# Convolution attention: queries and keys from one product of 128 rows, and four moves between partitions, from the third batch on

## What was changed

The first two batches are computed as before. From the third on (`APART = 2`), a new block of weights `q.T, k.T` gives queries on partitions 0 to 63 and keys on 64 to 127 in one product for each half of the columns. A batch then has four items, which stand in steps 1, 2, 4 and 6 (values in 4 and 6). ScalarE writes the high part of all 128 rows into `q_high`, VectorE the low part into `q_low`. SyncE then issues four moves from SBUF to SBUF: the keys' high and low parts from the upper halves of `q_high` and `q_low` into `k`, and, when both have landed, the queries' parts from the lower halves into the upper ones. TensorE waits for the last two ahead of the batch's first scores. The packed weights grow from 515 to 644 columns.

```diff
--- before.py
+++ after.py
@@ -131,10 +131,10 @@
     lag = 2
     with ExitStack() as ctx:
         t = ClearedTools(nc, ctx)
-        packed = t.sbuf("conv_packed", [P, 4 * C + 3])
-        wT = [packed[:, P * i:P * i + P] for i in range(3)]
-        bv = packed[:, 3 * C:4 * C]
-        bq, bk, gamma = (packed[:, 4 * C + i:4 * C + i + 1] for i in range(3))
+        packed = t.sbuf("conv_packed", [P, 5 * C + 4])
+        wT = [packed[:, P * i:P * i + P] for i in range(4)]
+        bv = packed[:, 4 * C:5 * C]
+        bq, bk, bqk, gamma = (packed[:, 5 * C + i:5 * C + i + 1] for i in range(4))
         q_high = [t.sbuf(f"q_high{i}", [P, N], F32R) for i in range(2)]
         q_low = [t.sbuf(f"q_low{i}", [P, N], F32R) for i in range(2)]
         k = [t.sbuf(f"k{i}", [P, N], F32R) for i in range(2)]
@@ -154,6 +154,8 @@
         proj_ready = t.sem("proj_ready")
         qk_high = t.sem("qk_high")
         qk_ready = t.sem("qk_ready")
+        moved = t.sem("k_moved")
+        doubled = t.sem("q_doubled")
         v_taken = t.sem("v_taken")
         score_ready = t.sem("score_ready")
         max_ready = t.sem("max_ready")
@@ -166,6 +168,25 @@
         zeros = t.sbuf("zeros", [P, 8 * C])
         zeroed = t.sem("zeroed")
         cleared = t.sem("cleared")
+        APART = 2
+        PLACES = {6: (1, 2, 3, 4, 5, 6), 4: (1, 2, 4, 6)}
+
+        def items_of(b):
+
+            return 6 if b < APART else 4
+
+        def pairs_of(b):
+
+            return items_of(b) - 2
+
+        def given_until(b, items):
+
+            return sum(items_of(i) for i in range(b)) + items
+
+        def taken_until(b, items):
+
+            return sum(pairs_of(i) for i in range(b)) + items
+
         block = ctx.enter_context(nc.Block())
 
         @block.sync
@@ -174,6 +195,15 @@
             sp.dma_start(packed[:, :], ins["conv_packed"]).then_inc(weights_loaded, 16)
             for b in range(1, B):
                 sp.dma_start(feats[:, b, :], x[b]).then_inc(x_loaded[b], 16)
+            low, high = slice(0, CQ), slice(CQ, P)
+            for b in range(APART, B):
+                sp.wait_ge(qk_ready, taken_until(b, 2))
+                sp.dma_start(k[b % 2][low, :].bitcast(F32), q_high[b % 2][high, :].bitcast(F32)).then_inc(moved, 16)
+                sp.dma_start(k[b % 2][high, :].bitcast(F32), q_low[b % 2][high, :].bitcast(F32)).then_inc(moved, 16)
+                sp.wait_ge(moved, 32 * (b + 1 - APART))
+                sp.dma_start(q_high[b % 2][high, :].bitcast(F32), q_high[b % 2][low, :].bitcast(F32)).then_inc(doubled, 16)
+                sp.dma_start(q_low[b % 2][high, :].bitcast(F32), q_low[b % 2][low, :].bitcast(F32)).then_inc(doubled, 16)
+            sp.wait_ge(doubled, 32 * (B - APART))
 
         @block.gpsimd
         def _(pool):
@@ -202,15 +232,15 @@
                     if b > 0:
                         pe.wait_ge(v_taken, b * 2 - 1 + item)
                 else:
-                    pe.wait_ge(qk_ready, b * 4 + item - 1)
+                    pe.wait_ge(qk_ready, taken_until(b, item - 1))
                 bank = proj[item % 2]
-                if item < 4:
-                    w = wT[item // 2]
+                if item < pairs_of(b):
+                    w = wT[item // 2 if b < APART else 3]
                     pe.matmul(bank[:, :], w[:, :], feats[:, b, HALF * (item % 2):HALF * (item % 2) + HALF],
                               start=True, stop=True).then_inc(proj_ready, 1)
                 else:
                     for j in range(4):
-                        at = P * (4 * (item - 4) + j)
+                        at = P * (4 * (item - pairs_of(b)) + j)
                         done = pe.matmul(bank[:, P * j:P * j + P], feats[:, b, at:at + P], wT[2][:, :],
                                          start=True, stop=True)
                     done.then_inc(proj_ready, 1)
@@ -218,7 +248,9 @@
             def scores(b, n):
                 s = b * NT + n
                 if n == 0:
-                    pe.wait_ge(qk_ready, b * 4 + 4)
+                    pe.wait_ge(qk_ready, taken_until(b, pairs_of(b)))
+                    if b >= APART:
+                        pe.wait_ge(doubled, 32 * (b + 1 - APART))
                 if s >= 2:
                     pe.wait_ge(exp_done, s - 1)
                 for h in range(2):
@@ -244,8 +276,8 @@
                 b, n = s // NT, s % NT
                 if s < TT:
                     scores(b, n)
-                    if 1 <= n <= 6 and b + 1 < B:
-                        project(b + 1, n - 1)
+                    if b + 1 < B and n in PLACES[items_of(b + 1)]:
+                        project(b + 1, PLACES[items_of(b + 1)].index(n))
                 if s >= lag:
                     attend((s - lag) // NT, (s - lag) % NT)
 
@@ -254,15 +286,17 @@
             dve.wait_ge(weights_loaded, 16)
 
             def take_values(b, h):
-                dve.wait_ge(proj_ready, b * 6 + 5 + h)
+                dve.wait_ge(proj_ready, given_until(b, pairs_of(b) + 1 + h))
                 dve.tensor_tensor(v[b % 2][:, 4 * h:4 * h + 4, :],
                                   proj[h][:, :].rearrange("p (a c) -> p a c", a=4),
                                   bv[:, :].unsqueeze(1).to_broadcast([P, 4, C]), ALU.add).then_inc(v_taken, 1)
 
             def take_low(b, item):
-                dve.wait_ge(qk_high, b * 4 + item + 1)
+                dve.wait_ge(qk_high, taken_until(b, item + 1))
                 at = slice(HALF * (item % 2), HALF * (item % 2) + HALF)
-                if item < 2:
+                if b >= APART:
+                    high, low, rows, bias = q_high[b % 2], q_low[b % 2], slice(0, P), bqk
+                elif item < 2:
                     high, low, rows, bias = q_high[b % 2], q_low[b % 2], slice(0, P), bq
                 else:
                     high, low, rows, bias = k[b % 2], k[b % 2], slice(CQ, P), bk
@@ -271,10 +305,10 @@
                                          ).then_inc(qk_ready, 1)
 
             def take_item(b, item):
-                if item < 4:
+                if item < pairs_of(b):
                     take_low(b, item)
                 else:
-                    take_values(b, item - 4)
+                    take_values(b, item - pairs_of(b))
 
             def row_max(s):
                 dve.wait_ge(score_ready, s + 1)
@@ -312,8 +346,8 @@
                 row_max(s)
                 if s >= 1:
                     scale_values(s - 1)
-                if 2 <= n <= 7 and b + 1 < B:
-                    take_item(b + 1, n - 2)
+                if b + 1 < B and n - 1 in PLACES[items_of(b + 1)]:
+                    take_item(b + 1, PLACES[items_of(b + 1)].index(n - 1))
                 if n in (3, 4) and b > 0:
                     measure(b - 1, n - 3)
             scale_values(TT - 1)
@@ -326,9 +360,9 @@
             act.wait_ge(weights_loaded, 16)
 
             def take_projection(b, item):
-                into, bias = ((q_high, bq), (k, bk))[item // 2]
+                into, bias = ((q_high, bq), (k, bk))[item // 2] if b < APART else (q_high, bqk)
                 at = slice(HALF * (item % 2), HALF * (item % 2) + HALF)
-                act.wait_ge(proj_ready, b * 6 + item + 1)
+                act.wait_ge(proj_ready, given_until(b, item + 1))
                 act.activation(into[b % 2][:, at], proj[item % 2][:, :], ACT.Identity,
                                bias=bias[:, 0:1]).then_inc(qk_high, 1)
 
@@ -343,8 +377,8 @@
                 take_projection(0, item)
             for s in range(TT):
                 b, n = s // NT, s % NT
-                if 2 <= n <= 5 and b + 1 < B:
-                    take_projection(b + 1, n - 2)
+                if b + 1 < B and n - 1 in PLACES[items_of(b + 1)][:pairs_of(b + 1)]:
+                    take_projection(b + 1, PLACES[items_of(b + 1)].index(n - 1))
                 exponent(s)
 
 
@@ -2575,8 +2609,9 @@
     q, k, v = (given["L0_conv_W" + x] for x in "qkv")
     column = lambda x: x.reshape(-1, 1)
     arrays["conv_packed"] = np.concatenate(
-        [q.T, q.T, k.T, k.T, v.T, np.broadcast_to(given["L0_conv_bv"], (P, C)),
+        [q.T, q.T, k.T, k.T, v.T, q.T, k.T, np.broadcast_to(given["L0_conv_bv"], (P, C)),
          column(np.tile(given["L0_conv_bq"], 2)), column(np.tile(given["L0_conv_bk"], 2)),
+         column(np.concatenate([given["L0_conv_bq"], given["L0_conv_bk"]])),
          np.broadcast_to(given["L0_conv_gamma"], (P, 1))], axis=1)
     kind = Expert("silu", 341)
     up = np.stack([given["L3_ffn_w1"], given["L3_ffn_w3"]], axis=1)
```

## What the kernel has to compute

```python
def _L0_conv_ref(x, Wq, bq, Wk, bk, Wv, bv, gamma):
    C = 128
    CQ = C // 2
    B, Ch, H, W = x.shape
    N = H * W
    xf = x.reshape(B, Ch, N)
    q = jnp.einsum('oc,bcn->bon', Wq, xf) + bq[None, :, None]
    k = jnp.einsum('oc,bcn->bon', Wk, xf) + bk[None, :, None]
    v = jnp.einsum('oc,bcn->bon', Wv, xf) + bv[None, :, None]
    scores = jnp.einsum('bcm,bcn->bmn', q, k)
    attn = jax.nn.softmax(scores, axis=1)
    out = jnp.einsum('bcn,bmn->bcm', v, attn)
    return gamma * out.reshape(B, Ch, H, W) + x
...
```

## Where the time went without the edit

| what | value |
|---|---|
| time, median of 3 runs | 1437.9 us (1436.93 to 1439.31) |
| the profiled execution's own time, and its span | 1436.42 us, 1434.7 us |
| TensorE matmul busy | 1192.1 us (83%) |
| VectorE busy | 919.6 us (64%) |
| ScalarE busy | 561.0 us (39%) |
| GpSimd busy | 590.4 us (41%) |
| mean granted TensorE clock | 0.873 of full speed |
| convolution attention | about the first 226 us of the span |

### Its profile

The page is one execution under the profiler, slowest core; times in us unless marked ns, Lnnn a source line. Parts: engine busy times, 40 slices in busy tenths (PEclk is TensorE's granted clock), DMA queues, the critical chain, the costliest instruction groups (busy, mean ns, idle before and its releaser), DMA issues. The chain is left out here.

```text
span 1434.7 us, 31184 instructions
## 1 busy us (share of the span) xinstructions
PE 1192.1 (83%) x11614; PEld 1030.4 (72%) x11614; DVE 919.6 (64%) x2231; ACT 561.0 (39%) x1293; POOL 590.4 (41%) x651
## 2 busy tenths in 40 slices
PE   7999998888482999999996663858489999999960
PEld 4555557677472999999994543635489999999960
DVE  4777775578661754466642876575638777788862
ACT  3444442146360655555554531533233332332310
POOL 5000002000336767757304772067300774577675
PEclk9999999899655999999997885669559999999985
DMA  8600000000402334434324110011002333334343
GB/s 321 283 0 1 0 1 9 1 1 1 141 21 69 115 119 129 123 113 119 100 64 165 51 45 2 1 47 53 26 30 67 119 112 103 104 109 117 106 133 104
DMA packets 87095, 115.66 MB, mean 81 GB/s; under 512 B 18371, under 2 KB 71142, under 8 KB 86694
## 3 DMA queue, kind: packets, MB, share of 16 engines
q1 hardware_dynamic: 65990, 62.92, 14.0%
q0 software_dynamic: 20960, 50.76, 10.9%
HBM read 53.19 MB, written 60.42 MB: 79 GB/s over the span
## 5 line engine op out<-in xcount | busy, mean ns | idle before, releaser
L1419 POOL DMA_INDIRECT sorted_rows<-s_normed,s_places x128 | 135.7, 1060 | 179.3 <-DVE s_places L1365 138.7
L1496 POOL DMA_INDIRECT gx_fetch<-sorted_results,g_places x128 | 132.6, 1036 | 129.4 <-DMA sorted_results<-gx_yq 66.5
L1496 POOL DMA_INDIRECT sx_fetch<-sorted_results,s_places x128 | 137.4, 1073 | 84.7 <-issue 32.8
L1579 PE MATMUL g_bank<-weights,gx_hT 128*128 x1360 | 165.7, 275 | 0.0
L1419 POOL DMA_INDIRECT sorted_rows<-g_normed,g_places x128 | 131.6, 1028 | 67.7 <-issue 36.3
L1579 PEld LDWEIGHTS g_bank<-weights,gx_hT 128*128 128x128 f32 x1360 | 158.4, 192 | 0.5 <-issue 0.5
L1542 PE MATMUL s_bank<-sx_xT_high,sx_w_now 128*128 128x256 f32 (+1 forms) x510 | 151.8, 298 | 1.1 <-DVE sx_hT L1654 0.6
L1544 PE MATMUL s_bank<-sx_xT_high,sx_w_now 128*128 128x256 f32 (+1 forms) x510 | 144.1, 283 | 0.0
L1543 PE MATMUL s_bank<-sx_xT_low,sx_w_now 128*128 128x256 f32 (+1 forms) x510 | 143.9, 282 | 0.0
L1607 ACT ACTIVATE gx_hT<-g_bank,gx_b_now 128x256 f32<-128x256 f32 x340 | 133.0, 482 | 3.0 <-PE g_bank L1579 3.0
L1579 PE MATMUL s_bank<-weights,sx_hT 128*128 (+1 forms) x1020 | 129.7, 276 | 2.9 <-DVE sx_yq L1665 1.4
(11 more groups left out here) (423 smaller groups left out, 2729.5 us busy)
## 6 DMA issues: line engine op xcount, KB each, us to landing
sorted_rows<-zeros POOLq DMA_DIRECT2D x29, 512.0 KB, 15.5
gx_xq<-sorted_rows SPq DMA_DIRECT2D x85, 128.0 KB, 2.0
sorted_results<-gx_yq SPq DMA_DIRECT2D x85, 128.0 KB, 1.9
sx_xq<-sorted_rows SPq DMA_DIRECT2D x85, 128.0 KB, 2.1
sorted_results<-sx_yq SPq DMA_DIRECT2D x85, 128.0 KB, 2.0
feats<-in_x SPq DMA_DIRECT2D x8, 512.0 KB, 7.0
out<-tokens SPq DMA_DIRECT2D x16, 256.0 KB, 4.0
s_raw<-in_silu_up SPq DMA_DIRECT2D x1, 2736.0 KB, 9.9
```

The costliest lines, as they stand in the source:

```text
L1419: pool.indirect_dma_start(out=sorted_rows[g], out_offset=bass.IndirectOffsetOnAxis(ap=places[:, at, r:r + 1], axis=0), in_=normed[:, at, : ...
L1496: pool.indirect_dma_start(out=fetch[n % 2][:, i, r, :], out_offset=None, in_=self.sorted_results[g], in_offset=bass.IndirectOffsetOnAxis(a ...
L1579: done = pe.matmul(down[u % 2][:, P * k:P * k + C], hT[u % 2][0:width, i, P * k:P * k + P], self.w_down[0:width, bass.ds(e, 1), i, :].rear ...
```

## Expected

TensorE was taken to bound the kernel where the change acts, busy all 40 us of each stretch from 60 to 140 us. 1437.9 - 10.3 (twelve items) + 0.2 (wider weights) = 1427.8 us; predicted 1428, range 1424 to 1434.

## Measured

| | before | after |
|---|---|---|
| time, median | 1434.3 us (1427.14 to 1439.31, 9 runs) | 1426.97 us (1424.02 to 1430.69, 9 runs) |
| profiled execution, its span | 1436.42 us, 1434.7 us | 1429.6 us, 1427.9 us |

What follows compares the result with a forecast made beforehand.

Steps and rivals of the forecast that it cites:

- The mechanism: Convolution attention: TensorE bounds it, so twelve fp32 items removed, 0.86 us each, save 10.3 us, all on the path.
- The step with an item that the prediction set beside the plain one: Kernel before: step with one item took 3.55 us from 139.49, against 2.64 us for a step without a projection.
- the 0.43 us between weight loads: Inside a run of fp32 products, weight loads stand 0.43 us apart, so an item of two records costs 0.86 us.
- the place of the first move: Third batch: first move falls from 60 us on, with queues all but empty (DMA share 0.02 and 0.00).
- The size of the moves: Each batch from the third: two rounds need about 8.6 us, at 4.3 us each, of 10.7 us available.
- the strongest way to a slower kernel: Moves land late: two rounds need 14 us, 20 us lost over six batches, time 1448 us; slower 0.04.
- The wider load: Start of kernel: packed weights grow by 64 KB, costing 0.2 us.

## Afterwards

### Why the prediction was right, and where a step of it failed

**The mechanism holds.** It was forecast that TensorE bounds the convolution attention, so that each of the 12 fp32 products taken from it (two in each of six batches) is worth its own time, 0.86 us. The time of a batch (from its first row maximum on VectorE to the next batch's) fell from 26.35 to 24.66 us, 0.85 us a product. With the products put back on TensorE alone, their results unread, and all else of the change kept, it was 26.37 us again and the kernel took 1436.32 us against 1426.97, 9.4 us more. The products' own time on TensorE is the main cause of the gain, and that run excludes the lighter VectorE and ScalarE as its source. With the products put back in the last three batches alone, those batches took 26.36 us and the two ahead of them 24.67. (The step with an item that the prediction set beside the plain one holds an item of the values, eight products of 128 columns, and not one of queries or keys; the 0.86 us rests on the 0.43 us between weight loads.)

**The time came out closer than the gain.** 1427.8 us were forecast and 1426.97 measured, but the forecast took 10.1 us from 1437.9, the median of three executions. Over nine executions the kernel before had 1434.3, and the gain was 6.3 us (3.7 to 9.0). So the hit to within 1 us is luck, and the gain of 10.1 us lies outside the measured interval.

**The step that failed is the place of the first move.** The prediction had the first move fall after 60 us, with empty queues. It was issued at 55.0 us, while GpSimd's zero fills, which it had issued from 16 to 34 us for a later stage, still ran (DMA share 1.03 from 50 to 60 us). The trace of the kernel before could have shown it: the third batch's scores began there at 66.62 us, the prediction had the first move issued 10.7 us ahead of such scores, so at about 56, and the window there reads 0.99 in the column of the DMA share:

```profile
50.00:60.00 10.00, 10.00 (x37) 5.92 (x36) 8.03 (x14) 5.27 (x10) 0.00 (x0) 1.00 0.99 404
```

The first round of moves landed at 63.1 us in place of about 59, the second at 67.1, and the third batch began its scores at 67.2 us, where the kernel before began them at 66.6. So of six batches' savings the first bought nothing: five periods of 1.69 us are 8.45 us, less 0.3 us that this batch came later (1.0 in a second profile). The attention's last row maximum came 8.2 us earlier in one profile and 7.5 in the other (218.67 us before; 210.49 and 211.19 after), where 10.1 us were forecast. Starting the packed product one batch earlier, wholly among the fills, agrees: its two rounds took 10.9 and some 9.8 us, TensorE stood for 8.9 us, the attention took 200.3 us from its first row maximum to its last against 200.8 before, and the one execution 1436.9 us. No run took the fills away, so their part is read from these times and not from their absence.

The late moves are not the whole of the missing time in these two profiles. From the first row maximum to the last the attention took 191.4 and 192.5 us against 200.8, so 9.4 and 8.4 us less, where 12 products are worth 10.2: the waits of 0.5 and 1.6 us took 0.8 and 1.8. The rest is a later start, by 1.2 and 0.9 us (first row maximum at 19.05 and 18.73 us against 17.83), which stays open (see the end). A prompt start would not have brought it back: in all five traces whose first moves are those of the third batch, these were issued between 52.8 and 55.0 us and the first round landed between 63.1 and 63.8. With half of the products put back the attention began at 17.49, TensorE waited 3.1 us, and the third batch's scores began at 68.3 us, later still.

The Trainium skill, "DMA: Bandwidth & Descriptors", "Issuing engines are not separate DMA queues", says that transfers started by SyncE and GpSimd run on the same 16 DMA engines and interleave. The traces agree: SyncE's round of moves took 8.1 us under GpSimd's fills and 4.2 us without.

**The size of the moves was right.** Two rounds were put at 8.6 us against 10.7 us available. From the fourth batch on they took about 8.3 us (issued at 80.38, last landing 88.65) of 11.2 us (the next scores began at 91.57). That TensorE would wait if they were slower, the strongest way to a slower kernel, is real: with each round done twice it waited 35.2 us in six batches and the kernel took 1473.23 us. In the changed kernel it happened in one batch of six.

**The wider load** (0.2 us forecast, for 64 KB more of weights) does not show: alone in the kernel before it took 1434.08 us, with the first product at 6.74 us against 7.07.

**Between 7.5 or 8.2 us in the attention and 6.3 us (3.7 to 9.0) in the whole no difference is shown.** The stages behind vary by more from one execution to the next. From the last row maximum to the end of the span, with the same work in each, the traces have 1216.0 us before, 1217.4 and 1209.7 in two executions of the changed kernel, 1214.9 with the products put back, 1214.0 with the wide load alone, 1208.7 with half of the products put back, 1214.5 with the moves done twice, 1217.6 with the moves one batch earlier. A stretch of it is known: from the end of the linear attention to the first scattered rows took 60.8 us in the changed kernel's first profile and 57.7 in its second, 57.8 before. Windows of 8 us at the same place in it, 16 us behind that end, of the kernel before and of the changed kernel's first and second profile:

```profile
373.10:381.10 8.00, 8.00 (x55) 8.00 (x54) 8.00 (x40) 7.19 (x17) 0.00 (x0) 0.71 1.00 283
```

```profile
365.00:373.00 8.00, 8.00 (x40) 8.00 (x39) 8.00 (x40) 6.24 (x15) 0.00 (x0) 0.50 1.00 282
```

```profile
367.10:375.10 8.00, 8.00 (x55) 8.00 (x54) 8.00 (x40) 7.26 (x18) 0.00 (x0) 0.71 1.03 291
```

TensorE is busy all 8 us in each, but in the first and the third the granted clock rose for a part of it (0.71 on the mean) and 55 matmuls were done against 40. The changed kernel had it one way and then the other, so it is chance between executions. This chance is 3.1 us of the 7.7 us by which the changed kernel's two profiles differ behind the attention. The Trainium skill, "TensorE: Matmul & The Clock Gate", "What's actually happening", says that the half rate is the default, that activity lifts it, and that the watch over activity runs free of the kernel's start, so that the point of the rise varies. The two executions of the same kernel agree, in that the rise came in one (0.71) and not in the other (0.50). With the products put back the whole kernel was 1.6 to 7.3 us slower than the kernel before, of which the attention shows 0.7; whether kernels with moves lose something behind the attention besides was not found.

### What to carry to other kernels

- Work taken from the engine that bounds a stage was worth its own time here (0.85 us a product, 0.86 forecast). It is so if what replaces it lands in the slack: compare the issue and landing of each new transfer with the step that needs it, in the first round too and not in the steady state alone.
- A transfer on another queue did not get past a backlog of fills: a round of moves took 8.1 and 10.9 us in place of 4.2. Find when the first one is issued and what the DMA engines do in that window, not in the window after.
- Where a wait can end only at a fixed time (here, when the fills are over), whatever comes sooner ahead of it gains nothing, and a longer wait can cost the clock besides (3.1 us of wait and the granted clock at 0.50 behind it).

### What the runs showed of the hardware that was not expected

- Behind a wait of TensorE of 0.5, 0.9 or 1.6 us the score records were 0.39 us long and 0.23 apart, at a granted clock of 1.00. Behind waits of 3.1, 4.7, 8.9 and 11.5 us they were 0.63 us long and 0.43 apart, at a granted clock of 0.50. In the kernel with the moves done twice some 14 us came so on top of 35.2 us of waits, an attribution by what was left over.
- Moves of 256 KB between the upper and lower 64 partitions of SBUF, two at a time and with no other transfers running, landed 2.9 and 3.6 us from issue.
- At the start the products' pace and the column of the granted clock disagree. Here is the second group of product records in the changed kernel, and a window of it:

```profile
11.71 3.65 PE L239 MATMUL proj<-feats,conv_packed 128*128 128x512 f32 x4 [1.27 <-DVE q_low L303]
```

```profile
13.00:14.00 1.00, 1.00 (x2) 0.39 (x2) 0.00 (x0) 0.18 (x1) 0.00 (x0) 1.00 1.04 418
```

The column of the granted clock says 1.00, but the four records took 3.65 us where they took 1.98 in the kernel before and in five of the other traces. Both profiles of the changed kernel have the slow group, and their attention began 1.2 and 0.9 us later than before; no other profile has it; nothing in the code ahead of it differs but for the extra columns of the load, which five others have too. Two of two may be chance; it is open.
